# Six slots of gate weights in place of four, w3's scale loaded amid w3's weights, x1's sums for pass two at other tiles

### What is the reference?

```python
def attn(x, filt):            # x (4, 4096, 1024) f32, filt (2048,)
    # correlation along the sequence, cut to the sequence's length
    conv = irfft(rfft(x^T, n=pad) * rfft(filt[::-1], n=pad), n=pad)
    return conv[:, :, L - 1:L - 1 + seq]^T
def tlin(x, w, s): return einsum('bsi,oi->bso', x, w) * s     # w ternary
def ffn(x):                   # 1024 -> 4096 -> 4096 -> 4096 -> 1024
    h = silu(tlin(x, w1, s1)) * tlin(x, w2, s2)               # the gate
    h = gelu(tlin(h, h1, sh1), approximate=False)
    h = gelu(tlin(h, h2, sh2), approximate=False)
    return tlin(h, w3, s3)
x = layernorm(x + attn(x, filt))                              # x1
out = layernorm(x1 + ffn(x1))
```

### What does the change do?

Two more slots of weights for the gate lie in the last quarters of planes S3 and S1 of R. The rounds of the gate take the pairs of slots (0,1), (2,3), (0,1) and then (4,5), (2,3), (0,1) in turn; the hidden layers keep slots 0 to 2. The first loads into slots 4 and 5 of a pass wait for the stores of what lay there: in pass one stores of the first stage, in pass two stores of output tiles 5 and 6. The load of `s3b` moves from behind block 15 of w3 to ahead of block 8. The sums for round 0 of pass two move from ahead of tiles 3 and 5 to ahead of tiles 2 and 4 of w3's second half in pass one.

```diff
--- before.py
+++ after.py
@@ -24,7 +24,7 @@
 NIC = D // 128
 NB = 16
 NSLOT = 3
-GSLOT = 4
+GSLOT = 6
 HST = NB * 4
 KPASS = NOG + 2 * HST
 
@@ -232,7 +232,8 @@
 
 
 
-    slots = [wq[i][:] for i in range(NSLOT)] + [R[:, S4, 12:16, :].rearrange("p b c -> p (b c)")]
+    slots = [wq[i][:] for i in range(NSLOT)]
+    slots += [R[:, a, 12:16, :].rearrange("p b c -> p (b c)") for a in (S4, S3, S1)]
     gs = [[gsa[:, i, :] for i in range(3)],
           [gsb[:, 0, :], gsb[:, 1, :], R[:, S7, 12:14, :].rearrange("p b c -> p (b c)")]]
     e0, e1 = ([Rf[:, a, 3, i * 512:(i + 1) * 512] for a in S6] for i in range(2))
@@ -240,7 +241,10 @@
     def slot_of(k):
 
         j = k % KPASS
-        return j % GSLOT if j < NOG else (j - NOG) % NSLOT
+        if j >= NOG:
+            return (j - NOG) % NSLOT
+        r = j // 2
+        return 2 * (r if r < 2 else (0, 2, 1)[(r - 2) % 3]) + j % 2
 
     def loaded(k):
 
@@ -942,12 +946,12 @@
                     m = p * 16 + dh * NTP + tl
                     if dh == 0:
                         v.wait_ge(s_res[tl], 16 * (p + 1))
-                    if p + 1 < NP and dh == 1 and tl in (3, 5):
-                        if tl == 3:
+                    if p + 1 < NP and dh == 1 and tl in (2, 4):
+                        if tl == 2:
                             for i in range(4):
                                 v.wait_ge(s_x1T[i], 16 * (p + 2))
                             gate_wsum(p + 1, 0)
-                        x1_sums(p + 1, (tl - 3) // 2)
+                        x1_sums(p + 1, (tl - 2) // 2)
                     v.wait_ge(s_pw3, m + 1)
                     z = (ta, tbb)[m % 2] if m % 16 >= 14 else (c4, c3)[m % 2]
                     v.tensor_mul(z, bank(tl), s3b[:, cols]).then_inc(s_y, 1)
@@ -1268,12 +1272,23 @@
             if k == 0:
 
                 g.wait_ge(s_lo, len(split))
-            if k == GSLOT - 1:
-
-                g.wait_ge(s_ab, NT - 1)
-            elif slot_of(k) == GSLOT - 1 and k % KPASS == GSLOT - 1:
-
-                g.wait_ge(s_out[1], 32 * (k // KPASS))
+            p, j = k // KPASS, k % KPASS
+            if j == 3:
+
+                if p == 0:
+                    g.wait_ge(s_ab, NT - 1)
+                else:
+                    g.wait_ge(s_out[1], 32 * p)
+            elif j in (6, 7):
+
+                if p > 0:
+                    g.wait_ge(s_out[j - 1], 32 * p)
+                elif j == 6:
+                    for i in range(2):
+                        g.wait_ge(s_pbst[i], 16)
+                else:
+                    for i in range(2):
+                        g.wait_ge(s_x1fst[i], 16 * ((NM - 1 - i) // NXF + 1))
             u = before(k)
             if u is not None:
 
@@ -1295,9 +1310,10 @@
             for j in range(HST):
                 load_slot(k + NOG + HST + j, h2_h[j, :, :])
             for j, (a, q) in enumerate(W3CELL):
+                if j == 8:
+                    g.dma_start(s3b[:], s3b_h).then_inc(s_s3b, 16)
                 g.wait_ge(s_step, last_step(p, q))
                 g.dma_start(R[:, a, 4 * q:4 * q + 4, :], w3_h[j, :, :].rearrange("p (b c) -> p b c", b=4)).then_inc(s_w3[j], 16)
-            g.dma_start(s3b[:], s3b_h).then_inc(s_s3b, 16)
 
     with nc.Block() as block:
         block.tensor(tensor_program)
```

### What did one profiled run look like?

How to read it: one execution, slowest core, us unless ns; L and a number is a source line. 1 busy time by engine, 2 the same in 40 slices (tenths; PEclk the granted TensorE clock), 3 DMA queues, 4 the chain that set the end, 5 groups by cost and what they waited for, 6 DMA issues and landing times.

```text
span 2417.8 us, 30615 instructions; the slowest of 8 cores (2408.1 to 2417.8 us)
## 1 busy us (share of the span) xinstructions
PE 2367.3 (98%) x10724; PEld 1066.5 (44%) x10942; DVE 1367.8 (57%) x2129; ACT 550.4 (23%) x835; POOL 188.5 (8%) x359
## 2 busy tenths in 40 slices
PE   9999899999999999999999999999999999999998
PEld 4444334444444444444444344444444444444443
DVE  8997666644444844444417776654545754545416
ACT  5333444211111111111101445211111111111100
POOL 0000000000000000000110000000000000000100
PEclk9999999999999999999999999999999999999999
DMA  7676454455555555555694444445545444545591
GB/s 216 203 194 130 68 82 78 79 88 87 88 87 88 88 88 87 88 87 88 101 208 110 90 77 88 80 87 88 88 87 89 87 88 87 88 87 88 100 195 70
DMA packets 86597, 247.57 MB, mean 102 GB/s; under 512 B 24096, under 2 KB 24096, under 8 KB 86448
## 3 DMA queue, kind: packets, MB, share of 16 engines
q0 software_dynamic: 51008, 185.69, 45.4%
q1 hardware_dynamic: 35440, 59.91, 8.2%
HBM read 404.95 MB, written 20.97 MB: 176 GB/s over the span
## 4 chain that ended last, share of the span: by engine, by line
PE 86%; DMA 5%; DVE 4%; DVEq 2%; issue 2%; ACT 0%; SPq 0%; POOL 0%; ACTq 0%; POOLq 0%
PE pp L530 64%; PE pp L445 11%; PE pp L553 5%; PE pp L324 2%; PE pp L325 2%; PE pp L326 2%; DMA s3b_sb<-s3b 2%; DMA wq<-w 1%; DMA R<-w 1%; DMA stg<-x 1%; DVEq L954 1%; DMA x1f<-Pb 0%; DVE Rf L955 0%; DVE Rf L867 0%; DVEq L921 0%
## 5 line engine op out<-in xcount | busy, mean ns | idle before, releaser
L530 PE MATMUL pp<-R,ws 128*128 128x512 bf16 x5018 | 1139.8, 379 | 5.4
L530 PEld LDWEIGHTS pp<-R,ws 128*128 128x128 bf16 x5120 | 500.9, 98 | 604.4 <-issue 0.5
L816 DVE TENSOR_TENSOR ws<-wq 128x512 bf16<-128x512 bf16 x256 | 108.4, 424 | 674.7 <-PE pp L530 333.6
L530 PE MATMUL pp<-R,wq 128*128 128x512 bf16 x2007 | 480.0, 379 | 2.2
L530 PEld LDWEIGHTS pp<-R,wq 128*128 128x128 bf16 x2048 | 200.4, 98 | 241.6
L1151 ACT ACTIVATE tb<-pp 128x512 f32<-128x512 f32 x64 | 38.2, 598 | 1043.7 <-PE pp L530 1011.1
L1286 POOL DMA_DIRECT2D wq<-h x256 | 135.7, 530 | 1429.2 <-PE pp L530 1295.7
L1092 ACT ACTIVATE R<-tb,scl_sb 128x512 bf16<-128x512 f32 x256 | 177.4, 718 | 227.8 <-DVE tb L847 190.8
L553 PE MATMUL pp<-R 128*128 128x512 bf16 x1003 | 220.1, 379 | 1.1
L445 PE MATMUL pp<-R,wq 128*128 128x512 bf16 x752 | 178.6, 381 | 1.6 <-ACT Rf L1105 0.7
L819 DVE TENSOR_TENSOR ws<-wq 128x1024 bf16<-128x1024 bf16 x256 | 175.2, 685 | 0.0
(11 more groups left out here) (122 smaller groups left out, 1676.7 us busy)
## 6 DMA issues: line engine op xcount, KB each, us to landing
wq<-h POOLq DMA_DIRECT2D x256, 512.0 KB, 5.4
wq<-w POOLq DMA_DIRECT2D x48, 512.0 KB, 6.4
R<-w POOLq DMA_DIRECT2D x48, 512.0 KB, 17.2
stg<-x SPq DMA_DIRECT2D x22, 1024.0 KB, 7.0
Rf<-x1f SPq DMA_DIRECT2D x16, 512.0 KB, 24.5
out<-Rf SPq DMA_DIRECT2D x32, 256.0 KB, 2.2
x1b<-x1b SPq DMA_DIRECT2D x16, 256.0 KB, 6.6
x1f<-x1f SPq DMA_DIRECT2D x8, 512.0 KB, 7.4
```

Source lines behind the costliest of these rows:

```text
L530: mm = t.matmul(bank(7 * rr + j), w[:, b * 128:(b + 1) * 128], R[:, a, 4 * q + b, :], start=q == 0 and b == 0, stop=q == 3 and b == 3)
L816: v.tensor_add(e[:, 0:512], quad(0, 1), quad(3, 4))
```

### How fast was the old version?

| | before |
|---|---|
| median of 3 runs | 2419.78 us (2417.29, 2419.78, 2458.66) |
| profiled execution, its own time | 2419.37 us |
| its span, slowest core (range of 8) | 2417.8 us (2408.1 to 2417.8) |
| granted TensorE clock, by core | 0.996 to 0.999 |
| TensorE busy | 2367.3 us, 98% |
| VectorE busy | 1367.8 us, 57% |
| ScalarE busy | 550.4 us, 23% |
| gate of pass one, two | about 222 to 434 us, 1324 to 1526 us |
| w3 of pass one, two | about 1208 to 1324 us, 2300 to 2411 us |

### What was predicted before the run?

It took TensorE, busy for 98% of the span, as the bound, with only its idle time to win. The gate's 14 us plus 4 us for the scale made 18 us, so 2401 us, range 2394 to 2411.

### Did it help?

Run time went down by 1.0%.

The kernel with the change took 2395.56 us (median of 6 runs) against 2420.13 us before; the ratio of the two is 0.9899, with a 95% interval of 0.9882 to 0.9916. That is about 24 us, or 1%, less: faster beyond the noise, and within the two per cent that the forecast called "within 2%". Some runs of both kernels took longer because one die ran at a lower clock; the ratio leaves them out, the medians do not.

A forecast was written before the change was run, and what follows sets the result against it.

The forecast's parts named there:

- The gate's term: Gate: 24.8 us of waits for VectorE, less 6.3 that stay, leave 18.5; three quarters, 14 us, were to go.
- the step that took the scale's gain as independent of the slots: Head of pass two: the late scale costs VectorE's backlog, 2.3 us plus perhaps 2 us; 4 us were added to 14.
- Main cause: Gate rounds: VectorE waits for loads of 7 to 9.5 us; six slots start them about 12 us earlier, hiding them.
- Nearly all of TensorE's idle time is in the gate: Gate: TensorE waits 24.8 us in 17 places for VectorE's last additions, and 2.3 us once for ScalarE entering pass two.
- the first wait: Early pass one: 6.3 us, ending with the last x1 tile's 11.72 us store, stays; so does the 0.78 clock behind it.
- The strongest way to the other side: Early scale and longer weight queue delay w3's later blocks or stores, clock drops, gate waits are VectorE's own latency: 2424 us.

### Why was the prediction right, and where its steps missed?

The forecast was 2401 us in a range of 2394 to 2411; the time was 2395.56 us, near the lower end; the gain was 24.6 us where 18 were forecast. The direction and the mechanism held. The gate's term was too small, the granted clock had no term, and the step that took the scale's gain as independent of the slots was wrong in kind.

**Main cause.** With four slots a weight block's load started only when TensorE had read the block in its slot for the last time, not long before VectorE came to make the new block's sums. The load took 7 to 9.5 us (by the trace 7.9 to 9.5 in the first gate's chain of waits, 6.1 to 7.2 in the second's), VectorE stood still at the head of the round, and TensorE then waited for VectorE. The forecast was that with six slots a load starts one round of 12 us earlier. It does: one block's load started at 239.6 us in place of 257.4 (18 us, as that round held the long first wait), a later one's at 255.5 in place of 269.6. VectorE's waits for loads in gate one fell from 50 us to 7.4 us on one core. Shown by two runs: the slots alone gave 2399.5 us beside 2416.3 us before, and the whole change with only its loads held back to the old starting points gave 2416.1 us, no gain (to within 3 us).

**Nearly all of TensorE's idle time is in the gate, 24.8 us for VectorE and 2.3 us for ScalarE.** Right: on core 4, the slowest before, 24.8 us became 6.4, and the 2.3 us went. The kernel ended 25.6 us earlier there (2417.8 to 2392.2 us).

**Of the 18.5 us behind the first wait three quarters, 14 us, go, since some come from VectorE's own order of work.** This is the mis-sized term. 4.6 us of the 6.4 left are the first wait, so 1.8 us of the 18.5 remained and 16.7 us, 90%, went. The discount had no row behind it: VectorE, busy for 107 of 160 us in the first gate before, had shown the slack to keep pace, and after the change TensorE ran 99.56 us without a break.

**The first wait, 6.3 us for the store of the last x1 tile, and the low clock behind it stay.** Nearly. The wait shrank to 4.6 us on that core; the store took 9.81 us in place of 11.72. Two weight loads that used to go out at 235.8 and 237.7 us, while the store was under way, now wait for it and go at 238.5 us. In the four kernels where they wait, the one with all other loads held back included, this first wait was 3.8 to 4.6 us on all 32 cores; in the two kernels with four slots 4.5 to 6.3 us on 16 cores. So some 1 us comes with these two loads' later start; no run changed that alone, so that they made the store quicker is likely and not shown. The low clock did stay: over the 16 us from 240 us its mean was 0.79 before and after.

**The sum had no term for the clock.** The removed waits on that core, 18.4 + 2.3 = 20.7 us, do not make up its 25.6 us. By stage, from one trace of each: up to the first product of the hidden layers with summed weights 16.9 us went, 13.8 of them waits; in w3 and the second gate 9.8 us, 7.1 of them waits; the hidden layers took 1.3 us more, 1.0 of it a new wait for summed weights. Part of the 5.8 us that the waits leave open is the granted clock. Between 256 and 300 us its mean was 0.96 before and 1.00 after, worth 44 x 0.04 = 1.8 us; in the second gate a stretch of 15 us stood at 0.90 before and 1.00 after, 1.5 us. These are estimates from means over stretches, 3.3 of the 5.8 us; the rest isn't assigned. Both low stretches hold or follow waits that are gone. The first of them was on four of the eight cores only. The Trainium skill's "TensorE: Matmul & The Clock Gate" (Part 1: The HAM clock gate) says that activity releases the throttle, with 1.2 GHz idle and 2.4 GHz busy; the trace agrees in so far as the clock of the kernel before was 0.50 of full speed, the lower of the two levels, from 244 to 248 us, right behind the wait of 6.3 us, and 1.00 from 252 us, with TensorE at work throughout.

**The scale and the sums together give 4 us, whatever the slots do.** The size was right, the independence wrong. On top of six slots the early scale gave 4.5 us; with four slots, or with six and the loads paced as with four, it gave nothing measurable (2416.1 us both times beside 2416.3, to within 3 us). With four slots TensorE's wait for ScalarE went, and its waits for VectorE grew: 9.4 us in place of 9.2 in all on one core. On top of six slots it acts through the slowest core: with the scale late, cores on which it landed 47.8 us or more after its issue waited 1.5 to 2.3 us for ScalarE at the head of pass two, cores with 46.5 us or less at most 0.2 us, and the slowest core of eight sets the time. On the slowest of them w3 and the second gate took 7.5 us more than on a core where the scale landed after 45.9 us: 3.9 us of waits and an estimated 3.3 us of lower clock behind them. The moved sums, tried with the scale early, gave nothing measurable (2395.0 us with them put back, in runs where the kernel before took 2416.3 us; 2395.6 with them moved, where it took 2420.1); they were not tried without it.

**The strongest way to the other side: the early scale and the longer queue of loads delay w3's later blocks or the stores.** It did not happen. w3 of pass one took 110.3 us on nearly every core of every kernel, with the scale ahead of block 8 or behind block 15, while the transfers stood at 162 to 179 GB/s over that stretch.

In one line: by the runs, 17 us for the slots and 4.5 us for the scale on top of them, 21.3 together, against 14 and 4 forecast. That the whole change gained 24.6 us, 3 more, was measured in other runs, where the kernel before took 3.8 us longer; the ratios, 0.9899 and 0.9916, do not tell the two gains apart.

### What carries over to other kernels?

Count a buffer's depth from the moment its slot is released to the first reader of the next block, and that reader may be another engine working a round ahead: here two pairs of slots left no room for a load of 6 to 9.5 us, and a third pair, in memory unused in that stage, bought 17 us. The Trainium skill's "Perfetto Trace Analysis" (Optimization Strategy) reads consistent bubbles on the engine that should be saturated as a sign that there may be too little room for the next tile; the trace agrees: TensorE had such a bubble in many rounds of the gate, and two more slots closed nearly all. Two delays ahead of the same engine need not add: here, with the larger one in place, removing the smaller gained nothing measurable, and 4.5 us once it was gone. So test a small fix again once the large one is in.

### What did the runs show of the hardware?

The load of the scale (512 KB) took 45 to 50 us from issue to landing when all sixteen loads of w3 (512 KB each as stored) were issued ahead of it, nine of them within 5 us on core 4. It took 13 to 17 us with eight issued ahead, the other eight right behind it. The transfer share was at about 1.0 in both, so how many loads stand ahead of a load decides much of its time; how much those behind it add was not measured. The time differed by up to 3.7 us between cores of one execution, and in both kernels with the late scale the cores with the longest were those with the extra wait for ScalarE. With all eight cores running dense matmuls the mean granted clock was 0.996 to 0.999 in every profiled execution; 512 matmuls of w3 took 110.51 us, 216 ns each.
